# Pairwise bilinear products: every fourth addition of half products as an accumulating transfer

## The edit

Of the 360 additions, those with number 3, 7, 11, ... 359 (90 of them) are no longer an instruction of GpSimd. GpSimd issues a transfer from SBUF to SBUF instead that adds `high` into `low`. Their `high` halves have three buffers of their own (`high_dma`), each with a semaphore. The waits of VectorE (for a free buffer) and of TensorE (for additions that are done) are split in the same way. For the space, the buffers of `mult` go from 18 to 14; those of `low` go from 14 to 15.

```diff
-MULT = 18
-LOW = 14
+MULT = 14
+LOW = 15
 HIGH = 4
+BY_DMA = 4
+HIGH_DMA = 3
...
+DMA_FOLDS = [sum(f % BY_DMA == BY_DMA - 1 for f in range(n)) for n in range(FOLDS[-1] + 1)]
+POOL_FOLDS = [n - d for n, d in enumerate(DMA_FOLDS)]
...
+        def by_dma(f):
+            return DMA_FOLDS[f + 1] > DMA_FOLDS[f]
+
+        def high_of(f):
+            return high_dma[:, DMA_FOLDS[f] % HIGH_DMA, :, :] if by_dma(f) else high[:, POOL_FOLDS[f] % HIGH, :, :]
...
             def sums(g):
                 first, end = g * TILES, (g + 1) * TILES
                 pe.wait_ge(prod_ready, FIRST_SLOT[end])
-                pe.wait_ge(fold_ready, FOLDS[end])
+                pe.wait_ge(fold_ready, POOL_FOLDS[FOLDS[end]])
+                for d in range(DMA_FOLDS[FOLDS[first]], DMA_FOLDS[FOLDS[end]]):
+                    pe.wait_ge(dma_fold_ready[d % HIGH_DMA], 16 * (d // HIGH_DMA + 1))
...
-                    if f >= HIGH:
-                        dve.wait_ge(fold_ready, f - HIGH + 1)
-                    product(v + 1, high[:, f % HIGH, :, :], twice(mult[:, n % MULT, 1, :]))
+                    d, h = DMA_FOLDS[f], POOL_FOLDS[f]
+                    if by_dma(f) and d >= HIGH_DMA:
+                        dve.wait_ge(dma_fold_ready[d % HIGH_DMA], 16 * (d // HIGH_DMA))
+                    elif not by_dma(f) and h >= HIGH:
+                        dve.wait_ge(fold_ready, h - HIGH + 1)
+                    product(v + 1, high_of(f), twice(mult[:, n % MULT, 1, :]))
...
                     pool.wait_ge(prod_ready, FIRST_SLOT[j] + 2)
-                    pool.tensor_tensor(low[:, j % LOW, :, :], low[:, j % LOW, :, :], high[:, FOLDS[j] % HIGH, :, :],
-                                       ALU.add).then_inc(fold_ready, 1)
+                    f = FOLDS[j]
+                    if by_dma(f):
+                        d = DMA_FOLDS[f]
+                        pool.dma_start(low[:, j % LOW, :, :], high_of(f), accum_op=ALU.add
+                                       ).then_inc(dma_fold_ready[d % HIGH_DMA], 16)
+                    else:
+                        pool.tensor_tensor(low[:, j % LOW, :, :], low[:, j % LOW, :, :], high_of(f),
+                                           ALU.add).then_inc(fold_ready, 1)
```

More of the change, by code:

```diff
@@ L115, in build @@
         high = sb("high", [P, HIGH, 2, CH])
+        high_dma = sb("high_dma", [P, HIGH_DMA, 2, CH])
         o_blk = sb("o_blk", [P, OUTS, CH])
@@ L130, in build @@
         fold_ready = sem("fold_ready")
+        dma_fold_ready = [sem(f"dma_fold_ready{i}") for i in range(HIGH_DMA)]
         sums_done = sem("sums_done")
```

## What the kernel has to compute

```python
p = inputs[:, rowidx]        # (2048, 780, 64)
q = inputs[:, colidx]        # (2048, 780, 64)
out = jnp.einsum('bie,fie,bif->bi', p, param, q)   # param: (64, 780, 64)
return out[:, None, :]
```

## Baseline

| what | value |
|---|---|
| time, median of 3 (lowest to highest) | 920.14 us (919.48 to 920.25) |
| the profiled execution, its own time | 919.36 us |
| span of its records | 917.5 us |
| TensorE matmul busy | 899.3 us (98%), 4800 instructions |
| VectorE busy | 886.5 us (97%), 788 instructions |
| GpSimd busy | 838.8 us (91%), 364 instructions |
| ScalarE busy | 64.0 us (7%) |
| transfers, mean over the span | 164 GB/s, 150.75 MB |

### One profiled run, no edit

How to read it: one execution, slowest core, us unless ns; L and a number is a source line. 1 busy time by engine, 2 the same in 40 slices (tenths; PEclk the granted TensorE clock), 3 DMA queues, 4 the chain that set the end, 5 groups by cost and what they waited for, 6 DMA issues and landing times.

```text
span 917.5 us, 12452 instructions
## 1 busy us (share of the span) xinstructions
PE 899.3 (98%) x4800; PEld 339.5 (37%) x4800; DVE 886.5 (97%) x788; ACT 64.0 (7%) x106; POOL 838.8 (91%) x364
## 2 busy tenths in 40 slices
PE   6999999999999999999999999999999999999996
PEld 2333333333333333333333333333333333333332
DVE  5999999999999999999999999999999999999995
ACT  0000000000000000000000000000000000000000
POOL 2899999999889999999978999999997999999997
PEclk9999999999999999999999999999999999999998
DMA  9843342437654524424675454342657435424210
GB/s 358 315 160 130 134 158 84 149 126 288 241 194 156 179 81 165 154 94 149 239 260 184 156 178 137 111 161 84 231 189 279 167 129 180 153 92 149 93 49 34
DMA packets 57225, 150.75 MB, mean 164 GB/s; under 512 B 6352, under 2 KB 6352, under 8 KB 57168
## 3 DMA queue, kind: packets, MB, share of 16 engines
q1 hardware_dynamic: 42048, 122.44, 38.6%
q10 hardware_dynamic: 15120, 27.53, 8.1%
HBM read 122.42 MB, written 27.53 MB: 163 GB/s over the span
## 4 chain that ended last, share of the span: by engine, by line
PE 98%; DMA 1%; issue 1%; DVE 0%; SPq 0%; DVEq 0%; ACT 0%
PE ps L172 76%; PE ps L186 22%; DMA moving<-xv 1%; DVE high L235 0%; DVEq L103 0%; ACT o_blk L266 0%; SPq L288 0%; SPq L295 0%; SPq L300 0%; SPq L280 0%; DVEq L234 0%
## 5 line engine op out<-in xcount | busy, mean ns | idle before, releaser
L257 POOL TENSOR_TENSOR low<-low,high 128x1024 f32<-128x1024 f32 x360 | 838.6, 2371 | 72.2 <-DVE high L235 71.9
L172 PE MATMUL ps<-moving,wT 64*128 64x512 f32 x3120 | 705.9, 600 | 8.1 <-DMA wT<-w 5.2
L172 PEld LDWEIGHTS ps<-moving,wT 64*128 64x128 f32 x3120 | 290.1, 187 | 424.1 <-issue 277.7
L235 DVE TENSOR_TENSOR low<-ps,mult 128x1024 f32<-128x1024 f32 x360 | 436.3, 1212 | 9.7 <-PE ps L172 9.5
L235 DVE TENSOR_TENSOR high<-ps,mult 128x1024 f32<-128x1024 f32 x360 | 435.9, 1211 | 0.0
L186 PE MATMUL ps<-low,pick 128*32 128x512 f32 x1680 | 203.1, 600 | 7.0 <-issue 4.1
L266 ACT ACTIVATE o_blk<-ps 128x512 f32<-128x512 f32 x105 | 62.7, 597 | 850.3 <-PE ps L186 850.3
L186 PEld LDWEIGHTS ps<-low,pick 128*32 128x32 f32 x1680 | 49.4, 109 | 149.0 <-DVE low L235 79.7
L235 DVE TENSOR_TENSOR low<-ps,xo 128x1024 f32<-128x1024 f32 x60 | 71.1, 1212 | 10.9 <-PE ps L172 10.9
L266 ACT ACT_TABLE_LOAD x1 | 1.3, 1283 | 0.7 <-PEq L342 0.7
L218 DVE MEMSET pick<- 128x64 f32 x1 | 0.1, 112 | 0.8 <-PEq L342 0.8
## 6 DMA issues: line engine op xcount, KB each, us to landing
wT<-w SPq DMA_DIRECT2D x156, 320.0 KB, 3.0
xo<-xd SPq DMA_DIRECT2D x60, 512.0 KB, 6.2
out<-o_blk ACTq DMA_DIRECT2D x105, 256.0 KB, 2.1
moving<-xv SPq DMA_DIRECT2D x40, 512.0 KB, 4.5
mult<-xm SPq DMA_DIRECT2D x36, 512.0 KB, 7.3
```

The source lines that it names most:

```text
L172: mm = pe.matmul(ps_slot(v)[:, u, :], wT[rows, v // GROUP % WSLOTS, v % GROUP * P:v % GROUP * P + P], x_pair[rows, :], start=True, stop=True)
L235: dve.tensor_tensor(to, ps_slot(v), by, ALU.mult).then_inc(prod_ready, 1)
L257: pool.tensor_tensor(low[:, j % LOW, :, :], low[:, j % LOW, :, :], high[:, FOLDS[j] % HIGH, :, :], ALU.add).then_inc(fold_ready, 1)
```

## Expected

VectorE was taken to set the pace, with GpSimd's relief shortening nothing and only the end on the path: 920.14 us plus 2.9 us for the last addition as a transfer gave 923.0 us, range 919.0 to 934.0.

## On the chip

The edit cost 1.4% of the run time.

The changed kernel takes 932.31 us (median of 4, 931.08 to 933.91), the kernel before 919.88 us beside it (919.48 to 920.25). The ratio is 1.0136, with a 95% interval of 1.0118 to 1.0154: slower by some 12.4 us. The profiled execution took 931.57 us, with a span of 929.6 us, 12.1 us more than before.

A forecast was written before the change was run, and what follows sets the result against it.

The forecast's parts named there:

- the allowance for late transfers: Middle: some of the 90 transfers may come late behind loads, so the range goes further up than down, to 934.0 us.
- the sum itself, 2.9 us for the end: End: sums start near 914.2 us instead of 911.32, 2.9 us later; 920.14 + 2.9 = 923.0 us.
- That taking work off GpSimd shortens nothing by itself: Middle: removing some 210 us from GpSimd, an engine that isn't last, by itself shortens nothing.
- The rival: Start and middle: some 9 us of VectorE's idle time, owed to late GpSimd additions, goes; 914 us; chance of faster 0.12.
- That the last addition would take 6 us as a transfer and lengthen the end by 2.9 us: End: addition 359 becomes a transfer taken at 6 us; sums start 2.9 us later, rest of the tail unchanged.
- That the latency fits before the sums in the middle: Middle: 6 us latency fits the some seven products, 7.9 us, left before the sums that read it.
- That a microsecond late is a microsecond that VectorE loses: Middle: each microsecond a transfer is late in a group's last tile is one that VectorE nearly loses.
- No term for the smaller `mult` and larger `low`: Buffer counts: the prediction names no effect and gives them no microseconds.

## Afterwards

### Why the prediction was right about the direction and short on the size

**Main cause.** The changed kernel is slower by 12.4 us (1.36%) because some accumulating transfers land later than the sums that read them allow. Ahead of the end there are seven places where such a transfer took 8.4 to 11.6 us, with a median of 5.4 over all 90; TensorE waited for them 8.0 us in all and, behind one of the waits, ran its sums 1.6 us longer at a lower clock, and VectorE, which sets the pace, ended 9.8 us later. With the sums set six slots later and the same transfers the kernel took 921.5 us in place of 932.3; with the loads of the vectors cut to an eighth, and nothing else, 922.7 us. The rest, 2.3 us, is the program's last addition, which nothing can hide.

The forecast was 923.0 us, in a range of 919 to 934. The 932.3 lies near its upper end, and what put it inside is the allowance for late transfers; the sum itself, 2.9 us for the end, is a quarter of the 12.4 us.

**That taking work off GpSimd shortens nothing by itself: nearly right.** GpSimd's busy time fell by 128 us, and VectorE's 886.9 us stayed what they were. With the sums later and the last addition on GpSimd the kernel took 917.3 us, against 919.0 us with later sums and all additions on GpSimd: some 1.5 us came of it, and the intervals of the two runs overlap. The rival, that some 9 us of VectorE's idle time are owed to late additions of GpSimd and go away, for 914 us, did not happen: even where nobody waited for the transfers it was 917.3 us.

**That the last addition would take 6 us as a transfer and lengthen the end by 2.9 us: right in kind, near in size.** From VectorE's end to the end of the span it was 11.6 us, and 9.3 before: 2.3 us. The transfer itself landed after 4.5 us, with no load beside it, and the sums started 5.0 us after the last product, where it was 3.2; the other 0.4 us is that these sums ran for 3.50 us in place of 3.06. The whole time responds by more: giving only this addition back to GpSimd took the kernel from 932.3 to 928.1 us, because the end then took 9.2 us and VectorE's end in that execution was 1 us earlier, with a clock that did not fall at the longest wait. Whether that second part is owed to the last addition is not shown.

**That the latency fits before the sums in the middle ("At 6 us that holds"): this step failed.** The room was sized rightly: some seven products, 7.9 us, against 8.55 us read at one late transfer. The latency was not. I took one typical figure, 6 us, and its median is indeed 5.4, but 20 of the 90 transfers took over 8 us, and the program waits for the slowest ones that have the least room: seven, all in the third or fourth tile of a group. The kernel often issues three or more loads of 512 KB within about 1.5 us, and the nine transfers issued beside or right behind so many took 9.3 to 11.6 us. The forecast named late transfers in its upward range and gave them no microseconds in the likeliest case; they were 9.8 of 12.1. The Trainium skill says (DMA: Bandwidth & Descriptors, section "Issuing engines are not separate DMA queues") that transfers issued by different engines run on the same 16 transfer engines and interleave. The trace agrees: behind three loads of 512 KB one transfer took 10.35 us, alone at the end one took 4.5.

**That a microsecond late is a microsecond that VectorE loses: right, and once too little.** The waits of 1.25, 1.04, 0.89 and 1.82 us left VectorE idle for 1.13, 1.14, 1.56 and 1.70 us. Some of it stands there without any late transfer too: about 0.3 us behind sums in general, and 0.60 at the place of the 1.56 in the kernel before. But the wait of 2.33 us cost 4.35, because TensorE's granted clock fell to 0.52 behind it (its 1.2 GHz level) and the next sums took 3.52 us in place of 1.92. In a run where the same place waited 1.81 us the clock stayed at 1.00, and VectorE lost 2.19 us.

**No term for the smaller `mult` and larger `low`: right.** The forecast left these buffer counts out without saying why. They alone, in the kernel before, gave 920.07 us, ratio 1.0002 (0.9993 to 1.0012).

### What to carry to other kernels

Before work moves from an engine to a transfer, compare the room before its reader, where that is least, with the slowest landing beside the kernel's own bursts of loads, not with the median; where the reader works in a fixed order, each late one stops everything behind it. The same move can be neutral or a small gain once the reader stands further back (here six slots, by one constant) and the last item of the program, which nothing can hide, stays on the engine: 917.3 us here, against 919.8 for the kernel before. And relieving an engine that does not set the pace is worth almost nothing: 128 us of GpSimd's time bought some 1.5 us here, if that.

### What the runs showed of the hardware

An accumulating transfer inside SBUF costs the transfer engines more than a load of the same bytes: 47.19 MB took 27.4% of the engines' time and 122.44 MB of loads 38.1%, which is 0.58% per MB against 0.31%, 1.9 times as much. The Trainium skill says of the reductions in collectives (Collectives: The Full Stack, section "The bandwidth ceiling: the fold count and why AG ≠ RS ≠ AR") that an add needs two source reads; a factor near two agrees with that, though no run here takes it apart (the loads come from HBM, the transfers from SBUF).

Issuing one such transfer kept GpSimd busy for 0.88 us, against 2.36 us for the addition that it replaced, and the fastest landed in 4.5 us; beside three or more loads of 512 KB such transfers took 9.3 to 11.6 us.

TensorE's clock can fall from 1.00 to 0.52 behind a single wait of 2.33 us in a stretch in which it was busy otherwise, and stayed up behind waits of 1.81 and 1.82 us in two executions; one fall and two stays don't tell what decides it.
